# Order of the small tiles in the weighted sums of a cross-attention, and the place of the masked small values

## The chip, the cores and the metric

The kernel runs on one core of a Trainium2 chip. Time is device time in microseconds (us) of one execution; the number given for a kernel is the median of several runs. The engines of a core run side by side, each through its own list of instructions in order, and wait for each other at semaphores: TensorE (PE; its weight loads are listed apart, as PEld), VectorE (DVE), ScalarE (ACT), GpSimd (POOL) and SyncE (SP), which here issues DMAs.

## What is computed

One decoder layer on x of 64 x 256 x 256 (64 batches of 256 tokens, width 256, 16 heads of 16): linear attention, cross-attention to a context of 77 positions, and a feed-forward part with quantized values. The change lies in the cross-attention. Cut to that, the reference is:

```python
x = x + _L0_attn_ref(_layernorm(x), Wqkv, Wout, bout)          # linear attention: first residual
# cross-attention of the normalised x
q = (x @ Wq).reshape(B, N, 16, 16).transpose(0, 2, 1, 3)
k = (context @ Wk).reshape(B, M, 16, 16).transpose(0, 2, 1, 3)  # M = 77
v = (context @ Wv).reshape(B, M, 16, 16).transpose(0, 2, 1, 3)
scores = jnp.where(mask, einsum('bhid,bhjd->bhij', q, k) * scale, max_neg)
attn = softmax(scores)
out = einsum('bhij,bhjd->bhid', attn, v)
x = x + out.transpose(0, 2, 1, 3).reshape(B, N, 256) @ Wo       # second residual
x = x + _L0_ffn_ref(_layernorm(x), w_gate, w_up, w_down)
```

The kernel computes a softmax as two sums over the 77 positions, the sum of the exponentials (the denominators) and the sum of exponentials times values (the weighted values), and divides.

## The kernel before

The first phase does both attentions for all 64 batches, the later phases the feed-forward part. In the first phase the engines' programs are written out by hand, one after the other in the order in which they are to run; there is no scheduler. Each engine has a function `body(b, par, h)` that is run for b = -2 to 64 (unrolled at both ends, in a loop between), and each step of a body is under the condition that its batch exists. A body works on three or four batches at once: in body b the cross-attention of batch b is done, and for batch b + 1 the linear attention, the first residual, the second norm, the queries of the cross-attention, and the keys and values of the context.

The 77 context positions are padded to 80 and cut into 64 and 16. The 64 are handled by pairs of heads (two heads of 64 positions fill 128 partitions), the 16 by eight heads at once (8 x 16 = 128). The exponentials `expT` have five chunks: 0 holds the 16 last positions of all heads, 1 to 4 hold the pairs. So each of the two sums has a column part and a small part on PE:

- `denominators`: eight matmuls with the ones columns `O1` (128 rows, 32 columns: the profile's form 128*32, line L1036), then eight with `O2` on the small chunk (32 rows, 32 columns: 32*32, L1040). The last one raises `p_den`.
- `weighted_values`: eight with the pair values `V1` (128*32, L1050), then eight with the small values `V2` (32*32, L1054). The last one raises `p_av`.

An f32 matmul appears as two instructions in the profile, so each block of eight as sixteen. The four column tiles of a block, picked by `home(j, g)`, lie side by side on the array; a small tile takes one of its 32 x 32 cells, and O2 and V2 take the same eight cells. Results go to PSUM banks 4 and 5 (denominators) and 6 and 7 (weighted values).

Around it, for the steps that the prediction follows:

- `small_values` on DVE (L638) masks the 16 last positions' values from PSUM bank 2 into `V2`, two buffers by parity; it waits for PE's `p_v` and raises `v_v2`. In body b it is done for batch b + 1. Before the change it stands behind `first_residual` (L645 and the statistics L494).
- `pair_values` on ACT (L813, two instructions) masks the 64 first positions' values from the same bank into `V1`, once `v_v2` is there, and raises `a_v1`.
- `quotient` on ACT: L822 takes the logarithm of the denominators (waits for `p_den`), L824 the exponential of its negative; `a_rd` is raised.
- `exact_quotient` and `cross_attention` on DVE: L660, L663 (waiting for `a_rd`), and L668 (for `p_av`).
- `low` on DVE (L587) makes the low half of a value that is split in two f16 parts, for xn1T, xn2T and oT. PE's `queries(4, ...)` (L1010 on xn2T) starts with the high part and waits for the low one of `xn2T` after four of its twelve matmuls; `project(1, oT, ...)` (L999) waits for that of `oT` in the same manner.
- `normalise` on DVE (L508) waits for POOL's `rstd` (L361), which follows POOL's work on the keys (L382 to L388).

Of the kernel before, what the change touches and what calls it, by code (L numbers as in the profile page):

```python
# [49 lines left out]
NPAIR = HG // 2  # L50
# [45 lines left out]
def attention_phase(nc, ps, wh, wl, wscale, xmax, ident, xf, ld_xf, st_x2, st_xn, x2_d, xn_d, x, ctx, mask, wqkv, wout, bout,  # L96
                    wq, wk, wv, wo, wgate, wup, wdown, sb_in, sem_in):
    NB, N, D = x.shape
# [7 lines left out]
    with stack:  # L106
# [72 lines left out]
        V1 = [sb(f"V1{i}", [P, H // 2, 2, HD], F32) for i in range(2)]  # L179
        O1 = [sb(f"O1{i}", [P, 2, HD], F32) for i in range(2)]  # L180
        V2 = [sb(f"V2{i}", [P, 2, 2, HD], F32) for i in range(2)]
# [4 lines left out]
        expT = sb("expT", [P, NCH5, 2, N], F32)  # L186
# [40 lines left out]
        p_v, a_v1, v_v2, g_one = sem("p_v"), sem("a_v1"), sem("v_v2"), sem("g_one")  # L227
# [60 lines left out]
        def exps_until(b, c):  # L288

            return NCH5 * b + CHUNKS.index(c) + 1  # L290
# [183 lines left out]
        def _(dve):  # L474
# [11 lines left out]
            for i in range(2):  # L486
                vec.memset(ctxin[i][:], 0.0)
                last = vec.memset(V1[i][:], 0.0)
# [145 lines left out]
            def small_values(b, par):  # L634
                dve.wait_ge(p_v, b + 1)
                if only(b, 0):
                    dve.wait_ge(g_c, 11)
                vec.scalar_tensor_tensor(out=V2[par][:].rearrange("p g a i -> p (g a) i"), in0=ps[:, 2, D:D + 2 * 2 * HD].rearrange("p (q i) -> p q i", i=HD),  # L638
                                         scalar=column(VALID2, b), in1=A4[:, :, None].broadcast_to([P, 4, HD]),
                                         op0=ALU.mult, op1=ALU.mult).then_inc(v_v2, 1)  # L640
# [35 lines left out]
            def body(b, par, h):  # L676
                s, t_ = there(b + 1), there(b)
                if t_:
                    maxima(b, 0)
                if only(b, NB - 1):  # L680
                    dve.wait_ge(p_smx, 1)
                    vec.tensor_reduce(smt[:], ps[0:3, 2, 0:P], AX.X, ALU.max).then_inc(v_smx, 1)
                if there(b + 2) and not only(b, -2):
                    normalise(0, b + 2, xin[par], xn1)
                if t_:
                    maxima(b, 1)
                if s:
                    masked_keys(b + 1)
                    linear_attention(b + 1)
                if only(b, 0):  # L690
                    spread_levels(2)
                if only(b, 1):
                    round_levels(2)
                if only(b, NB - 4):
                    spread_levels(1)
                if only(b, NB - 3):
                    round_levels(1)
                if only(b, NB - 2):
                    spread_levels(0)
                if there(b - 1):  # L700
                    dve.wait_ge(v_x2, b)
                    stats(2, b - 1, x2[1 - par])
                    aggregate(2, b - 1)
                if only(b, NB):
                    low_weights(1)
                if s:
                    dve.wait_ge(a_oT, b + 2)
                    low(0, oT, VUP, v_oTl)
                if only(b, NB - 1):
                    round_levels(0)  # L710
                    dve.wait_ge(p_smx, 2)
                    vec.tensor_copy(smx[:], ps[:, 2, P:P + 3]).then_inc(v_smx, 1)
                    dve.wait_ge(v_smx, 2)
                    vec.tensor_scalar(wscale[:], smx[:], 1.0 / WTOP, None, ALU.mult)
                    step(vec.reciprocal(rsm[:], smx[:]))
                if there(b - 1):
                    normalise(2, b - 1, x2[1 - par], xn3)
                if only(b, NB - 1):
                    for w in range(3):
                        scale_levels(w)  # L720
                if s:
                    first_residual(b + 1, 1 - par)
                    small_values(b + 1, 1 - par)
                    aggregate(1, b + 1)
                if there(b + 2) and not only(b, -2):
                    dve.wait_ge(a_xn[0], b + 3)
                    low(3, xn1T, NUP, v_xl[0])
                if s:
                    normalise(1, b + 1, x1[1 - par], xn2)
                if only(b, -1):  # L730
                    block_scales(2)
                if t_:
                    exact_quotient(b)
                    cross_attention(b)
                if only(b, NB - 1):
                    low_weights(0)
                if there(b + 3):
                    dve.wait_ge(ld_x[1 - par], 16 * nth(h, par, 3))
                    stats(0, b + 3, xin[1 - par])
                if s:  # L740
                    dve.wait_ge(a_xn[1], b + 2)
                    low(3, xn2T, NUP, v_xl[1])
                if there(b - 1):
                    dve.wait_ge(v_xn[2], b)
                    vec.tensor_reduce(at_batch(xmax, b - 1), xn3[:], AX.XY, ALU.max, apply_absolute_value=True)
                if t_:
                    low_quotient(b)
                if there(b + 3):
                    aggregate(0, b + 3)
                if only(b, -1):  # L750
                    block_scales(0)
                if only(b, 0):
                    block_scales(1)
                if s:
                    dve.wait_ge(a_q2, b + 2)
                    vec.scalar_tensor_tensor(out=q2T[1][:].rearrange("p k n -> p (k n)"), in0=ps[:, 4, :],
                                             scalar=QSCALE, in1=q2T[0][:].rearrange("p k n -> p (k n)"),
                                             op0=ALU.mult, op1=ALU.subtract).then_inc(v_q2l, 1)
                if t_:
                    second_residual(b, par, nth(h, par, 0))  # L760
                if there(b + 2):
                    masked_sums(b + 2)
# [143 lines left out]
        def _(pe):  # L906
            te = nc.tensor
# [70 lines left out]
            def small_values():  # L978

                for k in range(2):  # L980
                    for j in range(NPAIR):
                        c = slice(32 * j, 32 * j + 32)
                        last = te.matmul(ps[c, 2, D:D + 64].rearrange("p (g c) -> p g c", g=2), ctxT[:, k, JA:JP + JB],
                                         wv2[:, k, :].rearrange("p (g c) -> p g c", g=2)[:, :, c], start=(k == 0), stop=(k == 1))
                return last
# [37 lines left out]
            def home(j, g):  # L1023

                c = (j + g) % NPAIR
                return slice(32 * c, 32 * c + 32)

            def denominators(b, par):

                pe.wait_ge(g_one, b + 1)  # L1030
                pe.wait_ge(a_e, exps_until(b, 0))
                for g in range(2):
                    for j in range(NPAIR):
                        if g == 0 and j > 1:
                            pe.wait_ge(a_e, exps_until(b, 1 + j))
                        te.matmul(ps[home(j, g), 4 + g, 0:N], O1[par][:].rearrange("p a i -> p (a i)"), expT[:, 1 + j, g, :],  # L1036
                                  start=True, stop=False)
                for g in range(2):
                    for j in range(NPAIR):
                        last = te.matmul(ps[home(j, g), 4 + g, 0:N], O2[par][32 * j:32 * j + 32].rearrange("p a i -> p (a i)"),  # L1040
                                         expT[32 * j:32 * j + 32, 0, g, :], start=False, stop=True)
                last.then_inc(p_den, 1)

            def weighted_values(b, par):

                pe.wait_ge(a_v1, b + 1)
                pe.wait_ge(v_v2, b + 1)
                for g in range(2):
                    for j in range(NPAIR):
                        te.matmul(ps[home(j, g), 6 + g, 0:N], V1[par][:, g * NPAIR + j].rearrange("p a i -> p (a i)"),  # L1050
                                  expT[:, 1 + j, g, :], start=True, stop=False)
                for g in range(2):
                    for j in range(NPAIR):
                        last = te.matmul(ps[home(j, g), 6 + g, 0:N], V2[par][32 * j:32 * j + 32, g].rearrange("p a i -> p (a i)"),  # L1054
                                         expT[32 * j:32 * j + 32, 0, g, :], start=False, stop=True)
                last.then_inc(p_av, 1)

            def body(b, par, h):
# [112 lines left out]
            for n, src in enumerate((first[:], valid[:], some[:, 0:1].broadcast_to([NB, P]), validx[:, 0], validx[:, 1])):  # L1171
                last = te.matmul(ps[:, 7, n * NB:(n + 1) * NB], src, ident[0:NB, 0:NB], start=True, stop=True)
# [732 lines left out]
```

## Time and profile before

| | us |
|---|---|
| median of 3 runs | 2399.22 |
| lowest and highest run | 2398.33, 2399.6 |
| profiled execution | 2397.92 |
| span of the profiled execution, first to last instruction | 2396.2 |

| engine | busy us | share of the span |
|---|---|---|
| PE | 2327.8 | 97% |
| PEld | 1492.4 | 62% |
| DVE | 2032.3 | 85% |
| ACT | 1291.9 | 54% |
| POOL | 805.9 | 34% |

The attention phase takes the first 1340 us or so, the feed-forward phases the rest. The granted TensorE clock is 0.99 of full speed over the span. In a row of the profile L12 is line 12 of the kernel; a form such as 128*32 is rows and columns of the array that a matmul uses; ends of matmuls are modelled, so their starts are the better measure. "Idle" is the time that an engine stood still before an instruction, with the instruction of another engine that ended it.

### The profile page before, as it was taken

How to read it: one execution, taken by the hardware profiler on the slowest of the kernel's cores; microseconds unless marked ns; L12 is line 12 of the kernel's file. 1: busy time of each engine (PE TensorE's matmuls, PEld its weight loads, DVE VectorE, ACT ScalarE, POOL GpSimd, SP SyncE). 2: the span in 40 equal slices, each digit the busy share in tenths (PEclk: the TensorE clock that was granted, in tenths of full speed). 3: DMA queues.
4: the chain of work that ended last, by engine and by line, in shares of the span. 5: the costliest groups of instructions: out<-in, count | busy, mean ns of one | idle time of the engine just before them, and what ended most of it. 6: DMA issues, size and time to landing. Idle time of an engine off the chain costs nothing. (4 is left out here: it accounts for less than half of the span.)

```text
span 2396.2 us, 63089 instructions
## 1 busy us (share of the span) xinstructions
PE 2327.8 (97%) x21818; PEld 1492.4 (62%) x21818; DVE 2032.3 (85%) x3663; ACT 1291.9 (54%) x2063; POOL 805.9 (34%) x1339
## 2 busy tenths in 40 slices
PE   7999999999999999999998799999999899989999
PEld 5677777777777777777775344444444344458888
DVE  7888888888888888888888788889999999986665
ACT  4555555555555555555554477768888544433332
POOL 4444444444444444444444122224555300000000
PEclk9999999999999999999999799999999999999999
DMA  3111111111111111111110377767889899899996
GB/s 104 44 42 42 42 42 42 42 40 40 42 42 42 42 42 42 42 42 42 39 42 28 115 262 271 266 251 242 287 289 288 275 325 304 302 333 339 335 334 244
DMA packets 165053, 361.50 MB, mean 151 GB/s; under 512 B 17419, under 2 KB 57931, under 8 KB 165016
## 3 DMA queue, kind: packets, MB, share of 16 engines
q1 hardware_dynamic: 141128, 293.11, 37.0%
q10 hardware_dynamic: 23888, 67.91, 7.1%
q8 instruction: 22, 0.36, 0.1%
q14 instruction: 15, 0.12, 0.0%
HBM read 184.79 MB, written 176.16 MB: 151 GB/s over the span
## 5 line engine op out<-in xcount | busy, mean ns | idle before, releaser
L1801 PE MATMUL ps<-R,wh 128*128 (+1 forms) x2304 | 697.5, 381 | 8.7 <-DVE R L1494 4.2
L1801 PE MATMUL ps<-R,wl 128*128 (+1 forms) x1152 | 438.3, 380 | 0.0
L1801 PEld LDWEIGHTS ps<-R,wh 128*128 128x128 f16 x2304 | 226.0, 98 | 302.0 <-issue 21.9
L1876 PE MATMUL ps<-wh,R 128*128 128x256 f16 x1536 | 253.2, 274 | 3.7 <-DVE R L1656 3.7
L1876 PE MATMUL ps<-wl,R 128*128 128x256 f16 x768 | 210.1, 274 | 0.0
L597 DVE TENSOR_REDUCE mtile<-ps 128x16 bf16<-128x1280 f32 x128 | 191.0, 1492 | 11.5 <-PE ps L939 11.4
L1801 PEld LDWEIGHTS ps<-R,wl 128*128 128x128 f16 x1152 | 113.1, 98 | 129.5 <-issue 1.6
L358 POOL TENSOR_TENSOR ve<-mv,epst 128x2 f32<-128x2 f32 x192 | 38.3, 199 | 434.1 <-DVE mv L501 434.1
L1748 ACT ACTIVATE uq<-ps,sc 128x1024 int16<-128x1024 f32 x96 | 106.9, 1114 | 141.5 <-PE ps L1801 132.8
L1763 ACT ACTIVATE R<-R 128x1024 f16<-128x1024 int16 x96 | 94.4, 1046 | 154.8 <-PE ps L1876 145.3
L805 ACT ACTIVATE expT<-ps 128x512 f32<-128x512 f32 x320 | 163.6, 604 | 2.1 <-PE ps L963 1.4
L1876 PEld LDWEIGHTS ps<-wh,R 128*128 128x128 f16 x1536 | 150.8, 98 | 21.7 <-DVE R L1656 3.7
L1018 PE MATMUL ps<-wah,xn1T 128*128 128x512 f16 x512 | 155.5, 386 | 4.6 <-DVE xn1T L587 4.6
L1500 DVE TENSOR_REDUCE gtop<-gs 128x1024 f32 x96 | 117.1, 1220 | 30.7 <-ACT gs L1684 30.7
L367 POOL TENSOR_TENSOR xb<-xin,bias 128x512 f32<-128x512 f32 x64 | 81.3, 1271 | 177.9 <-DVE xn L508 167.1
L361 POOL TENSOR_TENSOR rstd<-ve,mhalf 128x2 f32<-128x2 f32 x192 | 134.5, 700 | 17.6 <-POOL ve L358 4.8
L508 DVE TENSOR_SCALAR xn<-x,mv,rstd 128x256 f32<-128x256 f32 x256 | 95.1, 414 | 45.3 <-POOL rstd L361 44.8
L1609 DVE TENSOR_TENSOR gs<-xf,uq 128x1024 f32<-128x1024 int16 x96 | 117.4, 1224 | 17.6 <-ACT uq L1748 16.8
L1458 POOL TENSOR_TENSOR R<-xf,R 128x1024 f32 x30 | 64.0, 2134 | 194.6 <-ACT R L1677 194.6
L1506 DVE TENSOR_REDUCE umax<-ps 128x1024 f32 (+1 forms) x96 | 118.8, 1238 | 4.1 <-PE ps L1801 4.1
L931 PE MATMUL ps<-ident,xn 128*128 128x128 f32 x768 | 106.9, 275 | 10.9 <-POOL A L427 7.3
L1601 DVE TENSOR_REDUCE pmax<-gs 128x1024 f32 (+1 forms) x96 | 116.3, 1212 | 0.0
(238 smaller groups left out, 5418.5 us busy)
## 6 DMA issues: line engine op xcount, KB each, us to landing
gate_scratch<-gs ACTq DMA_DIRECT2D x96, 512.0 KB, 3.0
product_scratch<-gs SPq DMA_DIRECT2D x96, 512.0 KB, 4.2
R<-product_scratch SPq DMA_DIRECT2D x96, 512.0 KB, 6.4
gf<-gate_scratch SPq DMA_DIRECT2D x48, 512.0 KB, 4.8
gs<-gate_scratch SPq DMA_DIRECT2D x48, 512.0 KB, 4.7
level_scratch<-gz SPq DMA_DIRECT2D x96, 256.0 KB, 3.2
xf<-level_scratch SPq DMA_DIRECT2D x96, 256.0 KB, 3.5
xin<-in_x SPq DMA_DIRECT2D x64, 256.0 KB, 2.6
```

Source lines behind the costliest of these rows:

```text
L361: pool.tensor_tensor(rstd[i][:], ve[i][:], mhalf[:], ALU.pow).then_inc(g_rs[i], 1)
L597: vec.tensor_reduce(mtile[:, t, :].rearrange("p (j r) -> p j r", j=NPAIR)[:, :, 0:4], ps[:, 4:8, 0:4 * JP].rearrange("p j (r k) -> p j r k ...
L805: sc.activation(expT[:, c, :, :], ps[:, 3 + c, :].rearrange("p (g n) -> p g n", g=2), ACT.Exp, scale=1.0 / (VUP * VUP)).then_inc(a_e, 1)
L931: last = te.transpose(ps[:, bank, k * N + t * P:k * N + (t + 1) * P], src[:, t, k * P:(k + 1) * P], ident[:])
L1018: last = te.matmul(ps[:, t, :], xn1T[i][:, k, t * P:(t + 1) * P], (wah, wal)[j][:, k * 3 * D + D:(k + 1) * 3 * D], start=(i == 0 and j == ...
L1500: vec.tensor_reduce(at(gtop, n * NP + j), gs[j][:], AX.XY, ALU.max)
L1506: vec.tensor_reduce(at(umax, u), pair(j), AX.XY, ALU.max, apply_absolute_value=True).then_inc(v_u, 1)
L1601: vec.tensor_reduce(at(pmax, u), gs[j][:], AX.XY, ALU.max, apply_absolute_value=True).then_inc(v_m, 1)
L1609: vec.tensor_tensor(gs[j][:].rearrange("p a c -> p (a c)"), zl[j], uq[j][:], ALU.mult).then_inc(v_p, 1)
L1748: nc.scalar.activation(uq[j][:].rearrange("p (a c) -> p a c", a=2), pair(j), ACT.Copy, scale=sc[:, KU:KU + 1]).then_inc(a_f, 1)
L1801: last = te.matmul(o, lhs[:, w, col:col + P], tokens(n, k, part), start=(k == 0 and q == 0), stop=(k == KC - 1 and q == 2))
L1876: last = te.matmul(o, lhs[par][:, c0:c0 + P], rhs[:, 2, w0:w0 + D], start=(k == 0 and q == 0), stop=(k == FT - 1 and q == 2))
```

## The change

On PE the V2 block moves ahead of the V1 block, so that it follows the O2 block; the wait for `v_v2` moves into the O1 block, ahead of its fifth matmul, and that for `a_v1` stands ahead of V1 alone. Start and stop flags of the two accumulations are exchanged with their order. On DVE `small_values` moves from behind `first_residual` to the place ahead of `low(0, oT, ...)`.

```diff
@@ DVE, body
                 if s:
+                    small_values(b + 1, 1 - par)
                     dve.wait_ge(a_oT, b + 2)
                     low(0, oT, VUP, v_oTl)
@@
                 if s:
                     first_residual(b + 1, 1 - par)
-                    small_values(b + 1, 1 - par)
                     aggregate(1, b + 1)
@@ PE, denominators
                         if g == 0 and j > 1:
                             pe.wait_ge(a_e, exps_until(b, 1 + j))
+                        if g == 1 and j == 0:
+                            pe.wait_ge(v_v2, b + 1)
                         te.matmul(ps[home(j, g), 4 + g, 0:N], O1[par][:].rearrange("p a i -> p (a i)"), expT[:, 1 + j, g, :],
                                   start=True, stop=False)
@@ PE
             def weighted_values(b, par):
 
-                pe.wait_ge(a_v1, b + 1)
-                pe.wait_ge(v_v2, b + 1)
                 for g in range(2):
                     for j in range(NPAIR):
-                        te.matmul(ps[home(j, g), 6 + g, 0:N], V1[par][:, g * NPAIR + j].rearrange("p a i -> p (a i)"),
-                                  expT[:, 1 + j, g, :], start=True, stop=False)
+                        te.matmul(ps[home(j, g), 6 + g, 0:N], V2[par][32 * j:32 * j + 32, g].rearrange("p a i -> p (a i)"),
+                                  expT[32 * j:32 * j + 32, 0, g, :], start=True, stop=False)
+                pe.wait_ge(a_v1, b + 1)
                 for g in range(2):
                     for j in range(NPAIR):
-                        last = te.matmul(ps[home(j, g), 6 + g, 0:N], V2[par][32 * j:32 * j + 32, g].rearrange("p a i -> p (a i)"),
-                                         expT[32 * j:32 * j + 32, 0, g, :], start=False, stop=True)
+                        last = te.matmul(ps[home(j, g), 6 + g, 0:N], V1[par][:, g * NPAIR + j].rearrange("p a i -> p (a i)"),
+                                         expT[:, 1 + j, g, :], start=False, stop=True)
                 last.then_inc(p_av, 1)
```

By this the lines from L1036 on are counted one to two higher in the changed kernel: O1 is L1038, O2 L1042, V2 L1050, V1 L1055.

On PE, in the loop of the bodies, the end of the denominators and the weighted values stand so before, with the semaphores that a row waits for:

```order
L1036 MATMUL ps<-expT,O 32x256 [waits a_e]
L1036 MATMUL ps<-expT,O 32x256 x4
L1040 MATMUL ps<-expT,O 32x256 x8
L1050 MATMUL ps<-expT,V 32x256 [waits v_v2,a_v1]
L1050 MATMUL ps<-expT,V 32x256 x7
L1054 MATMUL ps<-expT,V 32x256 x8
L1018 MATMUL ps<-wah,xn1T 128x512 [waits v_x1,v_xl0]
```

The same place in the changed kernel:

```order
L1038 MATMUL ps<-expT,O 32x256 [waits a_e]
L1038 MATMUL ps<-expT,O 32x256 [waits v_v2]
L1038 MATMUL ps<-expT,O 32x256 x3
L1042 MATMUL ps<-expT,O 32x256 x8
L1050 MATMUL ps<-expT,V 32x256 x8
L1055 MATMUL ps<-expT,V 32x256 [waits a_v1]
L1055 MATMUL ps<-expT,V 32x256 x7
L1018 MATMUL ps<-wah,xn1T 128x512 [waits v_x1,v_xl0]
```

The sixteen small tiles (L1042, L1050) now stand in a row, the sixteen column tiles on both sides of them, and the two waits apart.

On DVE, in the loop, the stretch from the third norm's aggregation to the second's stands so before (ISA is the setting of an address by the batch's number):

```order
L501 BN_AGGR mv<-st 128x2 x2
L587 SCALAR_TENSOR_TENSOR oT<-ps,oT 128x512 [waits a_oT]
L508 TENSOR_SCALAR xn<-x_0,mv,rstd 128x256 [waits p_xn2,g_rs2]
L508 TENSOR_SCALAR xn<-x_0,mv,rstd 128x256
L645 SCALAR_TENSOR_TENSOR x_0<-ps,xb 128x512 [waits g_xb,p_att]
L494 BN_STATS st<-x_0 128x6 [waits v_xn1,v_x1]
L494 BN_STATS st<-x_0 128x6
L638 ISA [waits p_v]
L638 SCALAR_TENSOR_TENSOR V<-ps,cols,A 128x64
L499 COPY fence<-mhalf 128x1 [waits v_st1]
```

The same place in the changed kernel:

```order
L501 BN_AGGR mv<-st 128x2 x2
L638 ISA [waits p_v]
L638 SCALAR_TENSOR_TENSOR V<-ps,cols,A 128x64
L587 SCALAR_TENSOR_TENSOR oT<-ps,oT 128x512 [waits a_oT]
L508 TENSOR_SCALAR xn<-x_0,mv,rstd 128x256 [waits p_xn2,g_rs2]
L508 TENSOR_SCALAR xn<-x_0,mv,rstd 128x256
L645 SCALAR_TENSOR_TENSOR x_0<-ps,xb 128x512 [waits g_xb,p_att]
L494 BN_STATS st<-x_0 128x6 [waits v_xn1,v_x1]
L494 BN_STATS st<-x_0 128x6
L499 COPY fence<-mhalf 128x1 [waits v_st1]
```

The small values have moved up past the low part of oT, the third norm, the first residual and its statistics.

## Rows read from the trace of the kernel before

**Rows 1.** Steady attention phase: busy (count) of PE, PEld, DVE, ACT, POOL; clock; DMA.

```profile
99.50:1240.00 1140.50, 1140.50 (x14145) 813.93 (x14144) 973.10 (x2376) 586.41 (x1298) 518.56 (x1076) 1.00 0.13 42
```

**Rows 2.** Timeline of PE (start us, us, what, xcount), about one batch.

```profile
603.73 0.38 PE L1010 MATMUL ps<-xn2T,wah 128*128 128x256 f16 x2
...
605.06 0.38 PE L999 MATMUL ps<-wah,o2T 128*128 128x256 f16 x2
...
606.37 1.06 PE L1157 MATMUL ps<-vtok,ktok 128*128 128x129 f32 x8
...
612.48 0.43 PE L983 MATMUL ps<-wv,ctxT 128*32 128x64 f32 x16
...
618.68 0.66 PE L1040 MATMUL ps<-expT,O 32*32 32x256 f32 x16
619.27 1.07 PE L1050 MATMUL ps<-expT,V 128*32 128x256 f32 x16
...
623.91 0.38 PE L1010 MATMUL ps<-xn2T,wah 128*128 128x256 f16 x2
...
624.35 0.61 PE L1010 MATMUL ps<-xn2T,wah 128*128 128x256 f16 x4
```

**Rows 3.** The same timeline in narrow windows: single waves of a block.

```profile
618.14 0.40 PE L1036 MATMUL ps<-expT,O 128*32 128x256 f32 x4
618.36 0.40 PE L1036 MATMUL ps<-expT,O 128*32 128x256 f32 x4
...
618.92 0.42 PE L1040 MATMUL ps<-expT,O 32*32 32x256 f32 x8
```

**Rows 4.** Timeline of DVE, the same batch; in brackets idle before, and its releaser.

```profile
614.76 0.69 DVE L587 SCALAR_TENSOR_TENSOR oT<-ps,oT 128x512 f16<-128x512 f32 x1 [0.47 <-ACT oT L862]
...
618.31 0.27 DVE L638 SCALAR_TENSOR_TENSOR V<-ps,cols,A 128x64 f32<-128x64 f32 x1
...
620.03 0.73 DVE L508 TENSOR_SCALAR xn<-x,mv,rstd 128x256 f32<-128x256 f32 x2 [0.66 <-POOL rstd L361]
620.83 0.69 DVE L660 TENSOR_TENSOR o<-ps,rden 128x512 f32<-128x512 f32 x1
...
622.96 0.74 DVE L494 BATCH_NORM_STATS2 st<-xin 128x6 f32<-128x256 f32 x2
623.62 0.67 DVE L587 SCALAR_TENSOR_TENSOR xn2T<-ps,xn2T 128x512 f16<-128x512 f32 x1
```

**Rows 5.** Timeline of ACT, the same batch.

```profile
617.85 0.60 ACT L800 ACTIVATE xn3T<-ps 128x512 f32<-128x512 f32 x1
618.78 0.74 ACT L813 ACTIVATE V<-ps,cols 64x128 f32<-64x128 f32 x2 [0.33 <-DVE V L638]
619.54 0.60 ACT L822 ACTIVATE rden<-ps 128x512 f32<-128x512 f32 x1
```

**Rows 6.** Timelines of PE and of DVE in an early batch.

```profile
79.74 0.61 PE L1010 MATMUL ps<-xn2T,wah 128*128 128x256 f16 x4 [0.52 <-DVE xn2T L587]
...
79.01 0.67 DVE L587 SCALAR_TENSOR_TENSOR xn2T<-ps,xn2T 128x512 f16<-128x512 f32 x1
```

**Rows 7.** Timelines of PE and of ACT in the last batch.

```profile
1328.23 0.66 PE L1040 MATMUL ps<-expT,O 32*32 32x256 f32 x16
...
1329.00 0.60 ACT L822 ACTIVATE rden<-ps 128x512 f32<-128x512 f32 x1 [1.31 <-PE ps L1040]
```

**Rows 8.** Waits from 100 to 1240 us (total us, times, longest us).

```profile
ACT V L813 <- DVE V L638: 18.4, 56, 0.3
```

**Rows 9.** Timeline of POOL, the same batch as rows 4.

```profile
619.30 0.69 POOL L361 TENSOR_TENSOR rstd<-ve,mhalf 128x2 f32<-128x2 f32 x1
```

**Rows 10.** Timeline of PE's weight loads, the same batch.

```profile
617.68 0.59 PEld L1036 LDWEIGHTS ps<-expT,O 128*32 128x32 f32 x16 [0.17 <-issue]
```

**Rows 11.** Weight loads grouped by line, 100 to 1240 us (xcount, busy us, mean ns, idle).

```profile
L1040 PEld LDWEIGHTS ps<-expT,O 32*32 32x32 f32 x896 | 10.0, 102 | 23.1 <-issue 23.1
```

## The prediction

> **What bounds the kernel now.** I read the table of busy time by stretch first. In the attention phase from 99.5 to 1240 us TensorE (PE) is busy all the time at the full clock (1.00, the 2.4 GHz level), VectorE (DVE) 973 of 1140 us [rows 1]. That alone would say: whatever shortens PE's work shortens the time. So I read one batch row by row next. A batch lasts 623.91 - 603.73 = 20.18 us [rows 2], and 64 batches make the phase.
>
> A busy PE can still be a PE that waits a little in each batch. The place is L1010 on xn2T, the second queries: after four matmuls it needs the low half of xn2T from DVE (L587). In an early batch PE plainly stops there: it goes on at 79.74 after 0.52 us idle, and DVE's op had ended at 79.01 + 0.67 = 79.68, so the hand-over takes 0.06 [rows 6]. In the steady batch DVE's op ends at 623.62 + 0.67 = 624.29 and PE goes on at 624.35, again 0.06 [rows 2, 4]. So PE waits for DVE there in the steady state as well, only very briefly: the twelve matmuls of L1010 take 605.06 - 603.73 = 1.33, the twelve of the same size at L999 606.37 - 605.06 = 1.31 [rows 2]. PE's spare time is about 0.02 us per batch, and two loops, PE's own and one through DVE, are as good as equally long. A gain needs both to get shorter.
>
> What holds DVE at that place? Read backwards [rows 4, 5]: L587 (623.62) stands behind the statistics (622.96), the quotient steps and L660 (620.83), which needs `rden` from ScalarE (ACT): L822 starts at 619.54, its second step L824 follows. L822 starts right behind L813 (618.78 + 0.74 = 619.52), and L813 had waited 0.33 us for DVE's V2 op, L638 (618.31 + 0.27 = 618.58). So today's loop runs PE, first residual, statistics, L638, L813, L822, L824, L660, L587, PE. L638 has no other business on that path: ACT's previous op ended at 617.85 + 0.60 = 618.45.
>
> **The change part by part.**
>
> *Matmul order.* Count, shape and operands stay. A block of full-height tiles (128*32) runs as four waves of four matmuls, 618.36 - 618.14 = 0.22 apart; a block of small tiles (32*32) as two waves of eight: the second starts at 618.92 - 618.68 = 0.24, the next block 619.27 - 618.92 = 0.35 after it [rows 2, 3]. O2's block therefore takes 0.59 (618.68 to 619.27), and V2's, of the same form and count, is taken for the same. Within a block the waves follow at 0.22; a change of shape costs about 0.13 more. Before, the shapes change four times (into O2, into V1, into V2, out of V2); after, three times. The two small blocks in one should take 0.24 + 0.22 + 0.22 + 0.35 = 1.03 instead of 1.18: PE's own work falls by 0.15 us per batch, 0.17 with the 0.02 that it waits. Bounds: nothing, if V2's waves don't follow O2's at 0.22, and 0.19, if the change out of V1 came cheaper too. I take 0.15; the nearest row is the 128*32 block, which puts two sets of weights through each tile one after the other in just this manner.
>
> *Weights of the merged block.* V2's tiles lie on the cells that O2's tiles use, so V2's weights must come in while O2 runs. The row of weight loads for L1036 shows this done in one block over all 128 rows: all 16 loads are through 0.59 after 617.68, at 618.27, while the block's matmuls run on past 618.36 [rows 3, 10]. Against this speaks the Trainium skill, TensorE: Matmul & The Clock Gate, section Part 3: Packing small matmuls — row/col tiling: a weight load overlaps running matmuls only when it is for another row group. The row disagrees with it for this shape, and I go by the row; what the rule would make of the time is the third rival.
>
> *The small values (L638) on DVE.* 0.27 us leave the place behind the first residual's statistics and go ahead of L587 on oT. There DVE idles 0.47 us for ACT [rows 4]. The matmuls that L638 reads (L983) are issued at 612.48 and take 0.43 [rows 2], over a microsecond before that hole, so the wait on `p_v` is over. Behind L638 stands L587, for which PE's output projection waits; 0.27 (0.19 with DVE's usual overlap of 0.08: 622.96 + 0.74 = 623.70, next start 623.62) in a hole of 0.47 leaves it where it is. Cost nothing; were the cover gone, up to 0.19 per batch on PE's projection.
>
> *What ACT gets.* L813 no longer waits: it starts at 618.45 and is done by 619.2. L822 then waits for the denominators themselves (`p_den`), which the change leaves where they were, ahead of V2. How early can it start? The last batch shows it: there ACT had idled 1.31 us for PE's L1040, and L822 started 1329.00 - 1328.23 = 0.77 after that block's start [rows 7]; in the steady batch it is 619.54 - 618.68 = 0.86 [rows 2, 5]. So L822, L824, L660 and L587 come 0.09 earlier (0.08 to 0.10 by rounding), not the 0.33 that L813 idled. This is the term that decides.
>
> *Is DVE free for it?* L660 also stands right behind L508, which is held by POOL's rstd (619.30 + 0.69 = 619.99) [rows 4, 9]. L508 ends at 620.03 + 0.73 = 620.76, so with the overlap of 0.08 L660 could start at 620.68, 0.15 earlier than 620.83. 0.09 fits; 0.06 is left. POOL's part itself isn't moved: DVE's earlier aggregation does not help an engine that is still at the keys then.
>
> *The moved waits.* `v_v2` now stands in the O1 block, for a V2 written a whole batch earlier, and L813's result is as old: both have long been met, cost nothing.
>
> *Sum.* Per batch the DVE loop falls by 0.09, PE's by 0.17; the longer one stays: 0.09, and PE then waits for DVE about 0.08 longer at L1010. L813 waits for L638 in 56 batches of the window [rows 8]; with the one on either side 58. In the first two and the last four bodies the weights' quantization keeps DVE and POOL busier, and I count nothing there (-0.2 to +0.2 in all). 58 x 0.09 = 5.2 us. The feed-forward phases are untouched. The profiled execution took 2397.92 us, its span 2396.2, so 2392.7 for such a run; the median of the runs is 2399.22, so **2394.0**.
>
> **The rivals.**
>
> *1. PE's whole gain is had.* If `p_den` came earlier too, DVE's limit of 0.15 would bind: 58 x 0.15 = 8.7, 2390.5 us. For it: PE's term is 0.17. Against: nothing ahead of O2's last matmul changes.
>
> *2. The gain is eaten on POOL and DVE.* L638 now runs beside POOL's work on the third norm, at the head of POOL's key work that ends in L508. Only 0.06 is in hand behind it; 0.15 later there and all is gone. Half of it: 2396.6, all of it: 2399.2. For it: rows of POOL beside DVE don't tell what one costs the other. Against: DVE worked beside the key work before as well.
>
> *3. The weights don't come in behind O2* (the rule above). Each of V2's two waves would then wait for its loads; a load of a small tile takes 102 ns [rows 11]. PE's term is 0.15 - 0.20 = -0.05, with its spare 0.02 a loss of 0.03 per batch: 2399.2 + 58 x 0.03 = 2400.9. Against: rows 10.
>
> *4. Slower: the denominators are done later.* Were a wave of V2 taken between O2's two waves, O2's second wave and with it `p_den` would come 0.22 later, L822 at 0.77 + 0.22 = 0.99 instead of 0.86, 0.13 later on the deciding loop: 58 x 0.13 = +7.5, 2406.7. It decides from 0.09 on. For it: no row shows two such blocks merged. Against: each V2 tile shares its cell with the O2 tile ahead of it, and in the 128*32 block tiles on one cell come in order.
>
> **How the numbers follow.** Forecast 2394.0, chance 0.64, own range 2393.0 to 2395.0 (0.08 to 0.10 per batch, the outer bodies, the scatter of the runs shown). Rival 1: 0.12. Rival 2: 0.13. Rival 3: 0.05. Rival 4: 0.06. A measurement of this kernel can tell about 0.2% from no change, that is 2394.4, and the forecast lies close to it: I give 0.72 of its chance to faster. Faster 0.64 x 0.72 + 0.12 = 0.58; same 0.18 + 0.13 + 0.05 = 0.36; slower 0.06. The range 2391.5 to 2397.5 takes in the forecast, most of rival 2 and the near part of rival 1, and leaves out 0.2.
>
> **What would show it.** In the changed profile: L1042 to L1055 (both small blocks) 1.03 instead of 2 x 0.59; ACT's L822 idle until PE's L1042, 0.77 after its start; L813 with no wait for L638; L638 in the hole ahead of L587 on oT, and that L587 where it was; L1010's twelve matmuls on xn2T 1.33 + 0.08 = 1.41 from start to the next line's, the wait in them still ending 0.06 behind L587; a batch of 20.09. It is wrong if L822 stays at 0.86 or later, if L1042 to L1055 takes 1.18, or if L660 is held by L508.

## The result and the profile after

| | before | after |
|---|---|---|
| median of 14 runs each, us | 2400.18 | 2394.40 |
| lowest and highest, us | 2398.19, 2403.46 | 2392.41, 2396.26 |
| ratio, 95% interval | | 0.9975 [0.9967, 0.9983] |
| profiled execution, its span, us | 2397.92, 2396.2 | 2394.81, 2393.1 |
| one steady batch, us | 20.172 | 20.085 |

The forecast was 2394.0 against a median of 2399.22, a ratio of 0.9978. The gain is 5.8 us, 0.25%; its interval reaches to both sides of the 0.2% that I had named as the least that can be told from no change.

A steady batch is taken here as the mean over many: from the start of L1010 on xn2T in an early batch to the same in a late one. In the kernel before these two rows of PE's timeline are 55 batches apart, (1229.07 - 119.64) / 55 = 20.172:

```profile
119.64 0.38 PE L1010 MATMUL ps<-xn2T,wah 128*128 128x256 f16 x2
...
1229.07 0.38 PE L1010 MATMUL ps<-xn2T,wah 128*128 128x256 f16 x2
```

In the kernel after they are 56 apart, (1225.47 - 100.70) / 56 = 20.085. Here too PE's timeline, with the places of [rows 2, 3] in one batch between them:

```profile
100.70 0.38 PE L1010 MATMUL ps<-xn2T,wah 128*128 128x256 f16 x2
...
617.86 0.66 PE L1042 MATMUL ps<-expT,O 32*32 32x256 f32 x16
618.32 0.64 PE L1050 MATMUL ps<-expT,V 32*32 32x256 f32 x16
618.88 1.07 PE L1055 MATMUL ps<-expT,V 128*32 128x256 f32 x16
...
622.92 0.38 PE L1010 MATMUL ps<-xn2T,wah 128*128 128x256 f16 x2
...
623.44 0.61 PE L1010 MATMUL ps<-xn2T,wah 128*128 128x256 f16 x4
624.32 0.38 PE L999 MATMUL ps<-wah,o2T 128*128 128x256 f16 x2
...
1225.47 0.38 PE L1010 MATMUL ps<-xn2T,wah 128*128 128x256 f16 x2
```

The two small blocks take 618.88 - 617.86 = 1.02 us, where two separate ones took 2 x 0.59 [rows 2]. The twelve matmuls of L1010 take 624.32 - 622.92 = 1.40, where they took 1.33: PE has become shorter and waits longer for xn2T.

The same batch on DVE and on ACT, to be held against [rows 4, 5]:

```profile
613.37 0.25 DVE L638 SCALAR_TENSOR_TENSOR V<-ps,cols,A 128x64 f32<-128x64 f32 x1
...
613.93 0.69 DVE L587 SCALAR_TENSOR_TENSOR oT<-ps,oT 128x512 f16<-128x512 f32 x1 [0.31 <-ACT oT L862]
...
619.19 0.74 DVE L508 TENSOR_SCALAR xn<-x,mv,rstd 128x256 f32<-128x256 f32 x2 [0.70 <-POOL rstd L361]
...
619.92 0.69 DVE L660 TENSOR_TENSOR o<-ps,rden 128x512 f32<-128x512 f32 x1
...
622.71 0.68 DVE L587 SCALAR_TENSOR_TENSOR xn2T<-ps,xn2T 128x512 f16<-128x512 f32 x1
```

```profile
617.52 0.72 ACT L813 ACTIVATE V<-ps,cols 64x128 f32<-64x128 f32 x2
...
618.63 0.60 ACT L822 ACTIVATE rden<-ps 128x512 f32<-128x512 f32 x1 [0.39 <-PE ps L1042]
619.26 0.63 ACT L824 ACTIVATE rden<-rden 128x512 f32<-128x512 f32 x1
```

L813 has no wait ahead of it any more. L822 has one, for PE's denominators, and starts 618.63 - 617.86 = 0.77 after O2's block does; before it was 0.86. L638 lies in the hole ahead of L587 on oT, and what is left of the hole, 0.31 us, still ends with ACT's oT. L824 ends at 619.26 + 0.63 = 619.89 and L660 starts at 619.92. L508 would have let it start at 619.19 + 0.74 - 0.08 = 619.85, so 0.07 us are left there.

The table of waits of the kernel after, from 100 to 1240 us (total us, times, longest):

```profile
ACT rden L822 <- PE ps L1042: 21.5, 56, 0.4
DVE oT L587 <- ACT oT L862: 17.4, 57, 0.3
PEld ps L1010 <- DVE xn2T L587: 11.1, 57, 0.2
```

The row of [rows 8], L813 for L638, is gone. The last row shows the wait that now stands behind PE in every batch.

### The profile page after: what moved, and what is told of

Its sections match the earlier page's. It is cut to its first block and busy times, and to the rows that moved or that the text cites. A ratio compares the mean times of both kernels' runs of the same rounds, so it can differ in the third digit from the quotient of the medians.

```text
span 2393.1 us, 63025 instructions
## 1 busy us (share of the span) xinstructions
PE 2320.0 (97%) x21818; PEld 1499.6 (63%) x21818; DVE 2038.1 (85%) x3663; ACT 1283.5 (54%) x2063; POOL 804.0 (34%) x1339
## 5 line engine op out<-in xcount | busy, mean ns | idle before, releaser
L358 POOL TENSOR_TENSOR ve<-mv,epst 128x2 f32<-128x2 f32 x192 | 38.2, 199 | 430.3 <-DVE mv L501 430.3
L361 POOL TENSOR_TENSOR rstd<-ve,mhalf 128x2 f32<-128x2 f32 x192 | 134.0, 698 | 17.6 <-POOL ve L358 4.8
L508 DVE TENSOR_SCALAR xn<-x,mv,rstd 128x256 f32<-128x256 f32 x256 | 95.2, 414 | 46.8 <-POOL rstd L361 46.3
L931 PE MATMUL ps<-ident,xn 128*128 128x128 f32 x768 | 106.4, 275 | 10.6 <-POOL A L427 7.1
```

The costliest lines, as they stand in the source:

```text
L361: pool.tensor_tensor(rstd[i][:], ve[i][:], mhalf[:], ALU.pow).then_inc(g_rs[i], 1)
L931: last = te.transpose(ps[:, bank, k * N + t * P:k * N + (t + 1) * P], src[:, t, k * P:(k + 1) * P], ident[:])
```

## The experiments

Theory: two loops of nearly equal length run through a batch, PE's own and the one through DVE, ACT's `quotient` and DVE again. Neither half of the change alone gains more than the 0.02 us by which the loops differ; both together gain what L822's wait lets through. One rival is that PE's work alone counts, since PE is busy all the time: then the order of the matmuls alone should bring the gain. The other is that the chain on DVE and ACT alone counts: then the move on DVE alone should bring it. The first four runs share 22 runs of the kernel before (median 2399.47), the others 17 (2397.63). All batch lengths are means over the steady batches.

| run | median us | ratio, 95% interval | steady batch us |
|---|---|---|---|
| DVE's move alone | 2396.46 | 0.9987 [0.9978, 0.9996] | 20.153 |
| PE's order alone | 2399.04 | 1.0002 [0.9993, 1.0011] | 20.175 |
| PE's order, quotient ahead of pair values | 2392.13 | 0.9967 [0.9955, 0.9979] | 20.088 |
| after, denominators earlier | 2389.48 | 0.9962 [0.9948, 0.9975] | 20.037 |
| after, denominators later | 2417.27 | 1.0083 [1.0068, 1.0098] | 20.517 |
| denominators earlier, old order on PE | 2399.53 | 1.0006 [0.9997, 1.0015] | 20.200 |
| after, small values behind oT | 2390.40 | 0.9970 [0.9959, 0.9982] | 20.089 |

**DVE's move alone.** The kernel before with `small_values` at its new place, PE as it was:

```diff
                 if s:
+                    small_values(b + 1, 1 - par)
                     dve.wait_ge(a_oT, b + 2)
                     low(0, oT, VUP, v_oTl)
...
                     first_residual(b + 1, 1 - par)
-                    small_values(b + 1, 1 - par)
                     aggregate(1, b + 1)
```

> The small values at their new place on VectorE, TensorE's order as before. Theory (two loops as good as equally long; TensorE's own has 0.02 us to spare per batch): ScalarE's L822 starts 0.77 us after the start of O2's block, as in the changed kernel, but TensorE can use only its 0.02: a batch of 20.15 us instead of 20.17, about -1.3 us in all (ratio 0.9995), and TensorE no longer waits for VectorE's low half of xn2T at L1010. Rival (the place of the small values alone makes the gain): a batch of 20.09, -5 us (0.9979).

L822's wait for the denominators is there (its row in the table of waits is the same 21.5 us in 56 batches). The table can't show whether PE still waits for xn2T: it has no such row here, but none for the kernel before either, whose wait of 0.02 us is too short for it. PE's timeline of this run can:

```profile
622.59 0.38 PE L1010 MATMUL ps<-xn2T,wah 128*128 128x256 f16 x2
...
623.03 0.60 PE L1010 MATMUL ps<-xn2T,wah 128*128 128x256 f16 x4
...
623.90 0.38 PE L999 MATMUL ps<-wah,o2T 128*128 128x256 f16 x2
```

The twelve matmuls take 1.31, as those of L999 did: PE runs without a stop. The batch falls by 20.172 - 20.153 = 0.019 us, and that is PE's spare time, which the prediction had put at 0.02. The rest of what the chain on ACT gained lies idle. Steady batches alone make 58 x 0.019 = 1.1 us; the medians are 3.0 apart, with an interval from 1.0 to 5.3 us.

**PE's order alone.** The matmuls and waits of the change, with L638 where it was, here against the kernel before (comments stand for the loops of a block):

```diff
@@ denominators, in the O1 block
+                        if g == 1 and j == 0:
+                            pe.wait_ge(v_v2, b + 1)
@@
             def weighted_values(b, par):
-                pe.wait_ge(a_v1, b + 1)
-                pe.wait_ge(v_v2, b + 1)
+                # V2's eight matmuls
+                pe.wait_ge(a_v1, b + 1)
                 # V1's eight matmuls
-                # V2's eight matmuls
```

> The small tiles of V2 behind those of O2 on TensorE, the small values at their old place on VectorE. Theory: the loop through the small values, ScalarE's L813 and L822, and VectorE is as long as before, so a batch stays at 20.17 us (ratio 1.000); TensorE saves 0.16 in the two sums and waits 0.16 longer at L1010. Rival (TensorE bounds the phase, so its order alone makes the gain): a batch of 20.02 to 20.09, -5 to -9 us (0.996 to 0.998).

Waits from 100 to 1240 us of this run:

```profile
ACT V L813 <- DVE V L638: 18.5, 56, 0.3
PEld ps L1010 <- DVE xn2T L587: 16.0, 56, 0.3
DVE o L660 <- ACT rden L824: 4.7, 28, 0.2
```

PE's timeline has the twelve matmuls of L1010:

```profile
623.64 0.38 PE L1010 MATMUL ps<-xn2T,wah 128*128 128x256 f16 x2
...
625.13 0.38 PE L999 MATMUL ps<-wah,o2T 128*128 128x256 f16 x2
```

They take 625.13 - 623.64 = 1.49, 0.16 more than before. So what the order saves on PE comes back as a wait for xn2T, and the time doesn't move. (The table's row for it, 16.0 us in 56 batches or 0.29 each, is idle time of the weight loads, which is longer than the wait of the matmuls.) Both rivals fall with these two runs. A PE that is busy all the time brought nothing by becoming shorter, and the chain through ACT alone only 0.13%; together they bring 0.25%, and the batch 0.086 us where the parts bring 0.019 and -0.004.

**Is it DVE's new place, or only ACT's wait?** PE's order with L638 where it was before, but on ACT `quotient` ahead of `pair_values`, so that L822 no longer stands behind L813's wait:

```diff
-                if s:
-                    pair_values(b + 1, 1 - par)
                 if t_:
                     quotient(b)
+                if s:
+                    pair_values(b + 1, 1 - par)
```

> TensorE's order as changed, small values at their old place on VectorE, but ScalarE takes the quotient (L822, L824) ahead of the pair values (L813), which wait for the small values. Theory (the place of the small values matters only by holding ScalarE back from the quotient): L822 starts 0.77 us after O2's block, a batch of 20.09 us, about -5 us (0.9979), the same as the changed kernel. Rival (it matters on VectorE itself, by freeing 0.2 us behind the first residual): a batch stays near 20.17, ratio 1.000.

```profile
ACT rden L822 <- PE ps L1042: 56.2, 56, 1.0
DVE oT L587 <- ACT oT L862: 27.1, 57, 0.5
PEld ps L1010 <- DVE xn2T L587: 11.3, 57, 0.2
```

In this table of waits L822 waits for PE alone, now 1.0 us a batch since ACT comes to it earlier, and the row in which PE's weight loads wait for xn2T has 11.3 us, next to 11.1 in the kernel after. The batch is 20.088. So DVE's 0.27 us at the old place were not what cost time; ACT's wait behind them was.

**The new place moved by one step.** The kernel after, with L638 behind L587 on oT:

```diff
                 if s:
-                    small_values(b + 1, 1 - par)
                     dve.wait_ge(a_oT, b + 2)
                     low(0, oT, VUP, v_oTl)
+                    small_values(b + 1, 1 - par)
```

> The changed kernel with the small values one place later on VectorE: behind the low half of oT, so no longer in the idle time ahead of it, but ahead of the third norm's L508, which POOL waits for. Theory: L508, POOL's key work and with it L508 of the second norm come about 0.18 us later; L660 has 0.08 and 0.17 us in turn to spare, so it comes 0.10 and 0.01 later: a batch of about 20.14 us, -2 us against the kernel before (0.9992), and L660 held by L508 in every other batch. Rival (only ScalarE's wait matters, the place on VectorE does not): the same as the changed kernel, 20.085 us, 0.9978.

This expectation missed: the batch is 20.089, only 0.004 longer than in the kernel after. DVE's timeline shows the margin used up:

```profile
616.42 0.73 DVE L508 TENSOR_SCALAR xn<-x,mv,rstd 128x256 f32<-128x256 f32 x2 [0.79 <-POOL rstd L361]
617.07 0.68 DVE L660 TENSOR_TENSOR o<-ps,rden 128x512 f32<-128x512 f32 x1
```

L508 starts at 616.42, and L822 had started at 615.77, 0.65 earlier; in the kernel after it is 619.19 - 618.63 = 0.56 in the batch shown and 0.48 in the one before it. So L508 came 0.09 and 0.17 us later, in turns, and the margin behind L660 was 0.07 and 0.16. It overran the margin by no more than 0.01 to 0.02. L660 now starts at L508's end less the usual overlap (616.42 + 0.73 - 0.08 = 617.07) in every batch. The hole ahead of oT was thus not needed for the gain; it left a reserve.

**The denominators later.** The kernel after with V2's matmuls ahead of O2's, which is the fourth rival of the prediction, made larger:

```diff
             def denominators(b, par):
                 # O1's eight matmuls
+                # V2's eight matmuls
                 # O2's eight matmuls, the last one raises p_den
             def weighted_values(b, par):
-                # V2's eight matmuls
```

> The changed kernel with the two small blocks exchanged on TensorE (O1, V2, O2, V1): the same matmuls, the same shape changes, but the denominators are done 0.43 us later in the batch (two waves of 0.22). Theory (the denominators, by ScalarE and VectorE, hold the batch at 20.085 us, one for one): a batch of 20.085 + 0.43 = 20.52 us, TensorE waiting 0.43 longer at L1010; against the kernel before 58 x 0.35 = +20 us (ratio 1.0084). Rival (the denominators are not on the path): the same as the changed kernel, 0.9978.

```profile
ACT rden L822 <- PE ps L1046: 44.8, 55, 0.8
...
PEld ps L1010 <- DVE xn2T L587: 34.4, 55, 0.6
DVE o L660 <- ACT rden L824: 25.4, 55, 0.5
```

`p_den` comes two waves later, 2 x 0.216 = 0.43 us, and the batch is 20.517 - 20.085 = 0.432 longer. Whatever delays the denominators goes into the batch one for one: the table of waits shows it passed on from L822 to L660 to PE, whose weight loads now wait 34.4 / 55 = 0.63 us a batch for xn2T where it was 11.1 / 57 = 0.19. So this run shows the deciding loop as the prediction drew it.

**The denominators earlier, with the new order and with the old.** Both sums move ahead of the third norm's transposes on PE, and ACT's L800 goes behind `quotient` (once on the kernel after, once with the old order on PE and DVE's move):

```diff
                     transpose_tiles(3, xn1, p_xn[0])
+                if t_:
+                    denominators(b, par)
+                    weighted_values(b, par)
                 if there(b - 1):
                     ...
                     transpose_tiles(0, xn3, p_xn[2])
-                if t_:
-                    denominators(b, par)
-                    weighted_values(b, par)
@@ ACT
-                if there(b - 1):
-                    ge(act, st_xn, 16 * KC * (b - 1))
-                    copy_xn(2, b - 1, 0, xn3T, 1.0)
                 if s:
                     pair_values(b + 1, 1 - par)
                 if t_:
                     quotient(b)
+                if there(b - 1):
+                    ge(act, st_xn, 16 * KC * (b - 1))
+                    copy_xn(2, b - 1, 0, xn3T, 1.0)
```

> The changed kernel, with TensorE's transposes of xn3 behind both sums instead of ahead of them (and ScalarE's copy of them behind the quotient), so that the denominators are done 0.43 us earlier in the batch. Theory (in the changed kernel the denominators, by ScalarE and VectorE, hold the batch at 20.085 us, and TensorE has 0.08 to spare): VectorE's L660 is now held by L508 instead, 0.06 us earlier on the average (its idle time is 0 and 0.08 in turn, and 0.08 of overlap comes on top): a batch of about 20.02, some 4 us less than the changed kernel, -9 us (0.9963) in all. Rival (something else holds the batch at 20.085): the same as the changed kernel, 0.9978.

> The run e4 with TensorE's sums in their old order (O1, O2, V1, V2): small values at the new place, transposes of xn3 behind the sums. Theory: nothing waits for VectorE any more and TensorE alone sets the batch; e1, where it did so too, has 20.153 us, and the transposes at their new place cost about 0.04 more (after a change of shape the second transpose follows 0.165 behind the first, not 0.109): 20.19 us, +1 us against the kernel before (ratio 1.0004). The difference to e4 (20.037) is then what the merged block saves on TensorE: 0.155. Rival (the merged block saves less, as e4 less e1 suggests: 0.116): 20.15 us, -1 us (0.9995).

PE's timeline of the run on the kernel after:

```profile
616.05 0.66 PE L931 MATMUL ps<-ident,xn 128*128 128x128 f32 x4
616.54 0.59 PE L1018 MATMUL ps<-wah,xn1T 128*128 128x512 f16 x2
...
617.83 0.60 PE L931 MATMUL ps<-ident,xn 128*128 128x128 f32 x4
618.27 0.59 PE L1018 MATMUL ps<-wah,xn1T 128*128 128x512 f16 x2
...
619.57 0.38 PE L1010 MATMUL ps<-xn2T,wah 128*128 128x256 f16 x2
...
620.88 0.38 PE L999 MATMUL ps<-wah,o2T 128*128 128x256 f16 x2
```

The twelve matmuls of L1010 take 1.31 here: PE waits for DVE no more, and in neither run does the table of waits have such a row. I had expected L508 to hold the batch at 20.02; it is PE itself, at 20.037. In both runs the transposes now stand behind the last block of the sums, V1 here and V2 in the run with the old order, and take longer there: 616.54 - 616.05 = 0.49 until the next line, against 618.27 - 617.83 = 0.44 for four others in the same batch. It is 0.49 behind V2 too (620.53 to 621.02 in that run's timeline). The 0.05 fit the 20.200 against 20.153 of the two runs with the old order. With PE the limit in both, and the transposes equally long, the difference of the two runs is the price of the order alone: 20.200 - 20.037 = 0.163 us per batch.

This is the shortest batch of all, 0.048 less than in the kernel after, some 2.8 us in 58 batches. The times can't tell the two apart: 0.9962 [0.9948, 0.9975] and 0.9975 [0.9967, 0.9983] overlap.

## Why the prediction was right, and where it was not

**Two loops, 0.02 apart: shown.** DVE's move alone brought 0.019 us a batch and left PE without a stop.

**The order saves PE 0.15 a batch: shown, a little low.** 0.163 by the two runs in which PE alone is the limit. The merged block took 1.02 for 1.03.

**V2's weights come in while O2 runs: shown.** The rule in the Trainium skill, TensorE: Matmul & The Clock Gate, section Part 3: Packing small matmuls — row/col tiling, that loads overlap running matmuls only for another row group, would have had each wave of V2 wait for its loads. The same section also says that a load into the background weights may be pulled ahead, and that is what the trace agrees with. Weight loads of the kernel after by line, 100 to 1240 us (count, busy us, mean ns, idle before):

```profile
L1055 PEld LDWEIGHTS ps<-expT,V 128*32 128x32 f32 x896 | 23.4, 109 | 32.6 <-issue 23.0
...
L1050 PEld LDWEIGHTS ps<-expT,V 32*32 32x32 f32 x896 | 17.0, 105 | 7.2
L1042 PEld LDWEIGHTS ps<-expT,O 32*32 32x32 f32 x896 | 10.0, 103 | 23.0 <-issue 23.0
```

The first loads of O2 and of V1, where the shape changes, have 23 us of idle time ahead of them, 0.41 a batch; V2's, on the same cells as O2's, have 7.2 in all, 0.13 a batch, and no releaser. Rival 3 falls.

**L638 costs nothing in the hole: shown.** DVE's wait ahead of L587 on oT went from 26.7 to 17.4 us in the same window and still ends with ACT. The run with L638 behind oT says more than the prediction did: its place hardly mattered.

**L822 0.09 earlier, the deciding term: shown.** 0.77 after O2's start, as the last batch had it [rows 7], and 20.172 - 20.085 = 0.087 us a batch. **0.06 left at L508:** 0.07 in the batch read and 0.16 in every other one. So rival 2 (the gain eaten behind L508) had a near miss, not a hit. Its price was too high: "0.15 later there and all is gone" was read from a batch with the smaller margin, and in the run with L638 behind oT L508 came 0.09 and 0.17 later in turns for 0.004 us a batch. **Rival 1** failed for the reason given, `p_den` came no earlier; where it does come earlier, PE's own work is the limit and not L508, as I had put it. **Rival 4** failed in the kernel after, since O2's and V2's waves keep their order, but its price was right: 0.432 us for two waves.

**After: PE waits 0.08 longer at L1010: shown, at 0.07.** 1.40 instead of 1.33 for the twelve matmuls, forecast 1.41; the batch 20.085, forecast 20.09.

**The outer bodies: mis-sized.** "In the first two and the last four bodies … I count nothing there (-0.2 to +0.2 in all)" was the step that missed. The medians fell by 5.8, of which 58 steady batches hold 58 x 0.087 = 5.0. In the two profiles the first bodies, from DVE's first L587 to L822 of the third batch, take 95.10 - 12.30 = 82.80 us before and 96.41 - 14.62 = 81.79 after, 1.0 less; the last ones, from L822 of the fifth-last batch to that of the last one, 1329.00 - 1244.88 = 84.12 and 1325.61 - 1241.27 = 84.34, 0.2 more. Between lie 57 batches, 1149.78 us before and 1144.86 after, 4.9 less. So the outer bodies gave -0.8. A part of the 1.0 may be the clock. These rows are the busy table of one stretch, before and then after (granted clock is the third number from the end):

```profile
31.00:36.00 5.00, 4.59 (x16) 2.37 (x17) 4.38 (x10) 1.65 (x5) 0.76 (x2) 0.66 0.00 0
```

```profile
31.00:36.00 5.00, 2.99 (x16) 1.58 (x17) 4.39 (x11) 2.35 (x6) 0.89 (x2) 1.00 0.00 0
```

The granted clock was 0.66 there before, so about two thirds of the stretch at the 1.2 GHz level, and full after. But PE's order with ACT's exchange had 0.68 in the same stretch and its first bodies took 82.16, so the clock is not all of it. The two halves of the change, both with 0.66 there, narrow it: PE's order alone took 94.88 - 12.08 = 82.80, as before, and DVE's move alone 94.15 - 11.93 = 82.22. So some 0.6 of the 1.0 came where L822 no longer stands behind L813's wait, by DVE's move or by ACT's exchange, and none with PE's order; this is read from one profile of each. Whether the other 0.4 is the clock or the two halves together stays open. The profile of after also began its first L587 2.3 us later, ahead of any changed code, so its span is only 3.1 shorter and the medians are the better measure.

**2394.0 for 2394.40: in part luck.** The forecast started from 2399.22, and the kernel before has a median of 2400.18 in the 14 runs, 0.96 more; the gain was 0.6 larger than forecast. The first raised the measured time and the second lowered it, so they nearly cancelled.

## What to carry to other kernels

When an engine is busy all the time, look at its hand-overs before its work: a wait of 0.02 us that ends a fixed lag behind another engine's op, batch after batch, says that two loops are equally long, and then a cut in either alone buys next to nothing (1.0002 and 0.9987 here, 0.9975 together). Price a removed wait by what its engine waits for next, not by its own length: L813's 0.33 was worth 0.09. And where the wait is gone, the exact place of the moved op matters little as long as the next margin holds it: the place ahead of oT, the one behind it, and the old one with ACT's exchange gave batches within 0.004 us of each other here.

## What the runs showed of the hardware that was not expected

**Transposes behind another shape.** Four f32 transposes (L931) take 0.44 us to the next line where they follow full-array matmuls and 0.49 right behind V1's 128*32 block or V2's 32*32 block. With the old order on PE the batch grew by 20.200 - 20.153 = 0.047 us when they were moved there. **POOL's hand-over to itself.** Ahead of the third norm's L508, from L358's end to L361's start, it took 0.07 us in one batch and 0.16 in the next, in the kernel after, in its timeline:

```profile
593.46 0.20 POOL L358 TENSOR_TENSOR ve<-mv,epst 128x2 f32<-128x2 f32 x1 [0.63 <-DVE mv L501]
593.73 0.70 POOL L361 TENSOR_TENSOR rstd<-ve,mhalf 128x2 f32<-128x2 f32 x1
...
613.54 0.20 POOL L358 TENSOR_TENSOR ve<-mv,epst 128x2 f32<-128x2 f32 x1 [0.55 <-DVE mv L501]
613.90 0.70 POOL L361 TENSOR_TENSOR rstd<-ve,mhalf 128x2 f32<-128x2 f32 x1 [0.17 <-POOL ve L358]
```

It goes with the two margins at L508, 0.16 in the first of these batches and 0.07 in the second. What makes POOL alternate was not tried.
